# A graph network on one core: the masks and sends of the first edge sort, and the two lists and the way back of the expert layer

**Profile.** How to read it: one execution, slowest core, us unless ns; L and a number is a source line. 1 busy time by engine, 2 the same in 40 slices (tenths; PEclk the granted TensorE clock), 3 DMA queues, 4 the chain that set the end, 5 groups by cost and what they waited for, 6 DMA issues and landing times.

```text
span 1928.5 us, 22491 instructions
## 1 busy us (share of the span) xinstructions
PE 1430.8 (74%) x6268; PEld 942.2 (49%) x6268; DVE 1218.3 (63%) x2839; ACT 579.1 (30%) x1685; POOL 1329.6 (69%) x1333
## 2 busy tenths in 40 slices
PE   5566567878888887669999966767667776668970
PEld 3333245655565555547876434334333333367860
DVE  6999977788888887656424125444444444485544
ACT  0687511146666664133233310000000000053420
POOL 0688577777777777779886637777777777606771
PEclk8799789889999999879999989888876667758995
DMA  4011143445544443301102573333333333313337
GB/s 95 10 32 31 22 106 107 107 104 146 133 117 123 117 117 106 109 4 34 32 2 61 144 226 109 105 106 105 107 105 106 105 105 106 96 54 99 102 102 218
DMA packets 105430, 183.77 MB, mean 95 GB/s; under 512 B 31189, under 2 KB 69544, under 8 KB 105181
## 3 DMA queue, kind: packets, MB, share of 16 engines
q0 software_dynamic: 56384, 134.58, 26.6%
q1 hardware_dynamic: 47617, 45.20, 8.6%
q10 hardware_dynamic: 1308, 2.56, 0.5%
HBM read 151.60 MB, written 30.38 MB: 94 GB/s over the span
## 4 chain that ended last, share of the span: by engine, by line
POOL 34%; PE 26%; DVE 19%; issue 13%; DMA 7%; DVEq 1%; ACT 0%; SPq 0%; POOLq 0%; ACTq 0%
POOL gath L914 31%; DVE hot_c L655 6%; PE ps L955 5%; PE ps L1397 4%; DMA gath<-y_tab,index_b 4%; PE ps L1361 4%; PE ps L1346 3%; DVE hot_r L646 2%; PE ps L1786 2%; PE ps L1797 2%; DMA gath<-h_tab,index_a 1%; DVE gath L994 1%; DVE acc L946 1%; POOL slot_tab_b L742 1%; DMA wide<-y_nodes 1%
## 5 line engine op out<-in xcount | busy, mean ns | idle before, releaser
L955 PE MATMUL ps<-gath,hot 128*125 128x260 f32 (+1 forms) x1808 | 614.4, 476 | 280.1 <-DVE gath L994 100.2
L955 PEld LDWEIGHTS ps<-gath,hot 128*125 128x125 f32 x1808 | 354.4, 221 | 498.9 <-DMA gath<-y_tab,index_b 177.3
L914 POOL DMA_INDIRECT gath<-h_tab,index_a x464 | 445.8, 961 | 150.7 <-issue 136.8
L914 POOL DMA_INDIRECT gath<-y_tab,index_b x440 | 416.1, 946 | 166.9 <-issue 122.5
L946 DVE TENSOR_TENSOR acc<-acc,ps 125x257 f32 (+1 forms) x672 | 284.6, 424 | 317.9 <-PE ps L955 288.9
L687 PE MATMUL ps<-hot_c,pay 125*128 125x440 f16 (+1 forms) x901 | 191.9, 365 | 66.5 <-ACT pay L676 63.1
L742 POOL DMA_INDIRECT slot_tab_b<-sent_word_b,sent_to_b x136 | 167.6, 1232 | 36.3 <-issue 36.3
L732 POOL DMA_INDIRECT slot_tab<-sent_word,sent_to x102 | 130.2, 1277 | 82.3 <-DVE sent_to L494 51.5
L676 ACT ACTIVATE pay<-hot_r,plan_b 125x128 f16<-125x128 f16 x578 | 172.0, 386 | 0.0
L687 PEld LDWEIGHTS ps<-hot_c,pay 125*128 125x128 f16 x901 | 87.1, 100 | 163.6 <-ACT pay L676 84.0
L994 DVE TENSOR_TENSOR gath<-gath,ps 128x1024 f32<-128x1024 f32 x116 | 136.1, 1215 | 0.0
(11 more groups left out here) (366 smaller groups left out, 1914.1 us busy)
## 6 DMA issues: line engine op xcount, KB each, us to landing
y_tab<-ybuf SPq DMA_DIRECT2D x25, 448.0 KB
gath<-h_tab,index_a POOLq DMA_INDIRECT x464, 2.8
gath<-y_tab,index_b POOLq DMA_INDIRECT x440, 2.8
h_tab<-hbuf SPq DMA_DIRECT2D x25, 113.8 KB
xa<-in_x SPq DMA_DIRECT2D x1, 2800.0 KB
xa<-in_x SPq DMA_DIRECT2D x5, 560.0 KB
xn_tab<-acc SPq DMA_DIRECT2D x25, 112.0 KB
out<-xa SPq DMA_DIRECT2D x5, 560.0 KB
```

Of the source, the lines that this page charges most:

```text
L914: p.indirect_dma_start(gath[:, ring(k) + s, 0:width], None, table, bass.IndirectOffsetOnAxis(ap=index[g][:, col:col + 1], axis=0)).then_in ...
L955: ins = t.matmul(ps[0:NP, 4 + q % 2, 0:width], hot[:, s, :], gath[:, s, 0:width], start=(e == 0), stop=(e == n - 1))
```

**Starting point.**

- median of three runs: 1930.99 us (1930.93 to 1933.14)
- the profiled execution: its time, its span: 1930.98 us, 1928.5 us
- busy: PE, DVE, ACT, POOL: 74%, 63%, 30%, 69% of the span
- chain that ended last, by engine: POOL 34%, PE 26%, DVE 19%, issue 13%, DMA 7%
- gathers of attention and relation (L914) in that chain: 31%
- mask instructions of the sorts (L655, L646) in that chain: 6%, 2%

**Task.**

```python
x = x + gat(layernorm(x), src, dst, W, a_l, a_r)
x = x + ffn(layernorm(x), wr, br, w1, b1, w2, b2)       # top 1561 nodes alone
x = x + relation(layernorm(x), src, dst, edge_type, self_W, self_b, rel_W)

def moe(tokens):                                         # the last stage
    probs = softmax(tokens @ router_w.T)
    rw, re = top_k(probs, 2);  rw = rw / rw.sum(-1)
    combine = zeros(N, 8).at[rows, re].set(rw)
    out = tokens
    for e in range(8):
        y = gelu(tokens @ w1[e] + b1[e]) @ w2[e] + b2[e]
        out = out + combine[:, e:e + 1] * y
    return out
x = x + moe(layernorm(x))
```

**Modification.** First sort: 18 steps instead of 19, so that 119 columns are sent. In each chunk of 9 or 8 edges, VectorE makes the weighed row mask of the first 5 or 4 by one instruction each, and ScalarE makes those of the last four alone, as relu(payload - payload x |number - row|). The payload is encoded a little differently for this. The sends of both sorts cover 128 partitions; the three further rows write zero to slots behind the table.

Experts: the choices are in two lists. The first holds all first choices and the second choices of 8 node tiles (40 tiles of 128), the second the rest (24 tiles). Results are stored in list order by plain DMA from SyncE; GpSimd gathers each node tile's two results by index, starting with the gather of expert tile 59. ScalarE weighs each into PSUM and VectorE adds it, the first twelve between expert tiles. The output is stored by tiles. The weights of the experts are worked out within the expert loop.

```diff
@@ -45,7 +45,7 @@
 SORT_N = 17
 SORT_STEPS = EC // SORT_N
 
-A_STEPS = 19
+A_STEPS = 18
 SENT = EC - A_STEPS * SORT_N
 
...
 SEND_FIRST, SEND_NORMED, SEND_FFN = 16, 1, 3
 CHUNKS = ((0, 9), (9, 17))
+
+LIT = (4, 4)
 
 TAIL = E // 128 // GRP
...
 CHOICE_AT = ((1, "up", 2), (1, "up", 6), (2, "up", 1), (2, "up", 4), (2, "up", 7), (2, "down", 1), (2, "down", 3), (3, "up", 2))
-MOE_TILES = (2 * N + EXP * 127) // 128
-MOE_BODY = 14
...
+
+
+EARLY = 8
+PARTS = ((0, NT + EARLY), (NT + EARLY, 2 * NT))
+LISTS = tuple((NP * (hi - lo) + EXP * 127) // 128 for lo, hi in PARTS)
+STARTS = (0, LISTS[0])
+MOE_TILES = sum(LISTS)
+MOE_BODY = 16
 MOE_TURNS = MOE_TILES // MOE_BODY
+Y_BODY = 8
+
+BACK = [(k, t) for t in range(EARLY) for k in range(2)] + [(0, t) for t in range(EARLY, NT)] + [(1, t) for t in range(EARLY, NT)]
+BACK_FIRST = NT + EARLY
+
+BACK_FROM, WEIGHED_FROM = LISTS[0] + 19, LISTS[0] + 12
 W1B = 2 * D + D + 2
-KTH = 32
 
 assert GROUPS * GRP == COLS and COLS_B <= COLS and SORT_STEPS * SORT_N == EC and PSTEPS * CHAINS == EC
-assert 127 * AWAY < N and MOE_TURNS * MOE_BODY == MOE_TILES and B_END + 8 <= GROUPS
+assert 127 * AWAY < N and MOE_TURNS * MOE_BODY == MOE_TILES and LISTS[0] % Y_BODY == 0 and MOE_TILES % Y_BODY == 0 and B_END + 8 <= GROUPS
 assert RANK_PHASE + (PSTEPS + 1) // 2 < B_PHASE
 
...
+        for word, to, columns, n in ((sent_word, sent_to, COLS, SENT), (sent_word_b, sent_to_b, COLS_B, SENT_B)):
+            p.memset(word[:, :], 0)
+            ins = p.iota(to[:, :], [[128, n]], base=128 * columns, channel_multiplier=1)
+        ins.then_inc(pool_ready, 1)
+
     def setup_sync(s):
         ev = lambda v: v.rearrange("(p c) -> p c", c=EC)
...
         low_bits, high_bits = plan["a"][:, 2, :], plan["a"][:, 3, :]
-        v.tensor_scalar(high_bits.bitcast(I32), local_f[:, :], 2.0 * 2 ** 23, 4.0 * 2 ** 23, ALU.mult, ALU.add)
-        v.tensor_scalar(tmp_e[:, :], oth_f["a"][:, :], float(LOW), 15.0 * LOW, ALU.is_ge, ALU.mult).then_inc(vector_step, vn.up())
-        v.wait_ge(vector_step, vn.n)
-        v.scalar_tensor_tensor(bits_a[:, :], oth_f["a"][:, :], 15.0 * 1024, tmp_e[:, :], ALU.add, ALU.add).then_inc(vector_step, vn.up())
-        v.wait_ge(vector_step, vn.n)
-        v.tensor_copy(low_bits, bits_a[:, :].bitcast(F16)).then_inc(planned, 1)
-        v.wait_ge(planned, 1)
-        v.tensor_tensor(sent_word[:, :], low_bits[:, EC - SENT:], high_bits[:, EC - SENT:], ALU.mult)
-        v.scalar_tensor_tensor(sent_to[:, :], plan["a"][:, 0, EC - SENT:], float(COLS), plan["a"][:, 1, EC - SENT:], ALU.mult, ALU.add
+        v.tensor_scalar(tmp_e[:, :], oth_f["a"][:, :], float(LOW), None, ALU.is_ge)
+        v.tensor_scalar(local_f[:, :], local_f[:, :], 2.0, 4.0, ALU.mult, ALU.add).then_inc(vector_step, vn.up())
+        v.wait_ge(vector_step, vn.n)
+        v.scalar_tensor_tensor(bits_a[:, :], tmp_e[:, :], -float(LOW), oth_f["a"][:, :], ALU.mult, ALU.add)
+        v.scalar_tensor_tensor(tmp_e[:, :], tmp_e[:, :], -256.0, local_f[:, :], ALU.mult, ALU.add).then_inc(vector_step, vn.up())
+        v.wait_ge(vector_step, vn.n)
+        v.tensor_scalar(high_bits.bitcast(I32), tmp_e[:, :], 2.0 ** 23, None, ALU.mult)
+        v.tensor_scalar(bits_a[:, :], bits_a[:, :], 15.0 * 1024, None, ALU.add).then_inc(vector_step, vn.up())
+        v.wait_ge(vector_step, vn.n)
+        v.tensor_copy(low_bits, bits_a[:, :].bitcast(F16)).then_inc(vector_step, vn.up())
+        v.wait_ge(pool_ready, SENDS)
+        v.wait_ge(vector_step, vn.n)
+        v.tensor_tensor(sent_word[0:NP, :], low_bits[:, EC - SENT:], high_bits[:, EC - SENT:], ALU.mult)
+        v.scalar_tensor_tensor(sent_to[0:NP, :], plan["a"][:, 0, EC - SENT:], float(COLS), plan["a"][:, 1, EC - SENT:], ALU.mult, ALU.add
                                ).then_inc(words_ready, 1)
+        v.tensor_scalar(turned_bits[:, :], low_bits, -1.0, None, ALU.mult).then_inc(planned, 1)
 
...
+
+    def lit(c):
+        return range(CHUNKS[c][1] - LIT[c], CHUNKS[c][1])
+
+    def edges_vector(v, i, c):
+        if i:
+            v.wait_ge(moved["a"], 2 * (i - 1) + c + 1)
+        for j in range(*CHUNKS[c]):
+            at = i * SORT_N + j
+            if j not in lit(c):
+                v.tensor_scalar(pay[:, 0, j, :], iota_r[0:NP, :], plan["a"][:, 0, at:at + 1], plan["a"][:, 2, at:at + 1],
+                                ALU.is_equal, ALU.mult)
+            v.tensor_scalar(hot_of["a"][:, j, :], iota_c[0:NP, :], plan["a"][:, 1, at:at + 1], plan["a"][:, 3, at:at + 1],
+                            ALU.is_equal, ALU.mult).then_inc(cols_hot["a"], 1)
+
+    def edges_scalar(a, i, c):
+        for j in lit(c):
+            at = i * SORT_N + j
+            ins = a.activation(apart[:, j, :], iota_r[0:NP, :], ACT.Abs, bias=plan["a"][:, 0, at:at + 1], scale=-1.0)
+        ins.then_inc(scalar_step, an.up())
+        if i:
+            a.wait_ge(moved["a"], 2 * (i - 1) + c + 1)
+        a.wait_ge(scalar_step, an.n)
+        for j in lit(c):
+            at = i * SORT_N + j
+            a.activation(pay[:, 0, j, :], apart[:, j, :], ACT.Relu, bias=plan["a"][:, 2, at:at + 1],
+                         scale=turned_bits[:, at:at + 1]).then_inc(rows_lit, 1)
+
+    def edges_tensor(t, i, c):
+        lo, hi = CHUNKS[c]
+        for j in range(lo, hi):
+            t.wait_ge(cols_hot["a"], i * SORT_N + j + 1)
+            if j in lit(c):
+                t.wait_ge(rows_lit, i * sum(LIT) + c * LIT[0] + j - lit(c)[0] + 1)
+            ins = t.matmul(ps[:, 6, 0:COLS], pay[:, 0, j, :], hot_of["a"][:, j, :], start=False, stop=False, skip_group_check=True)
+        ins.then_inc(moved["a"], 1)
+
+
+    def rows_hot_step(v, i, c):
         lo, hi = CHUNKS[c]
         n = hi - lo
         if i:
...
+    def list_rows(v, n):
+        lo, hi = PARTS[n]
+        for j in range(lo, hi):
+            v.tensor_scalar(hot_er[n][:, j - lo, :], iota_r[0:NP, :], slot_row[:, j:j + 1], float(j % NT + 1),
+                            ALU.is_equal, ALU.mult).then_inc(er_hot, 1)
...
     def moe_pool(p):
...
-        for u in range(MOE_BODY):
+        def bring_back(n):
+            k, t = BACK[n]
+            if n == 0:
+                p.wait_ge(back_ready, 1)
+            if n in (0, BACK_FIRST):
+                for j in range(Y_BODY):
+                    p.wait_ge(y_put[j], 16 * ((MOE_TILES if n else LISTS[0]) // Y_BODY))
+            if n >= GRP:
+                p.wait_ge(s_gath[back_slot(n)], slot_filled(back_slot(n), n // GRP - 1))
+            p.indirect_dma_start(back_rows(n, 128), None, y_slots[0 if n < BACK_FIRST else 1],
+                                 bass.IndirectOffsetOnAxis(ap=slot_i[:, k * NT + t:k * NT + t + 1], axis=0)
+                                 ).then_inc(s_gath[back_slot(n)], 16)
+
+        results = iter(range(2 * NT))
+        for u in range(MOE_TILES):
+            if u == LISTS[0]:
+                p.wait_ge(moe_ready, 2)
             gather_x(u)
-        p.wait_ge(moe_ready, 2)
+            if u >= BACK_FROM:
+                bring_back(next(results))
+        for n in results:
+            bring_back(n)
+
+    def moe_sync(s):
         for u in range(MOE_TILES):
-            p.wait_ge(y_done, u + 1)
-            p.indirect_dma_start(y_nodes, bass.IndirectOffsetOnAxis(ap=dest_i[:, u:u + 1], axis=0),
-                                 y_buf[:, u % MOE_BODY, :], None).then_inc(y_put[u % MOE_BODY], 16)
-            if u + MOE_BODY < MOE_TILES:
-                gather_x(u + MOE_BODY)
+            n = int(u >= LISTS[0])
+            at = (u - STARTS[n]) * 128
+            s.wait_ge(y_done, u + 1)
+            s.dma_start(y_slots[n][at:at + 128, :], y_buf[:, u % Y_BODY, :]).then_inc(y_put[u % Y_BODY], 16)
...
+    def scale_result(a, n):
+        k, t = BACK[n]
+        if n == 0:
+            a.wait_ge(back_ready, 2)
+        if n >= 2:
+            a.wait_ge(combined, n - 1)
+        a.wait_ge(s_gath[back_slot(n)], slot_filled(back_slot(n), n // GRP))
+        a.mul(scaled_p(n), back_rows(n, NP), coef[:, k * NT + t:k * NT + t + 1]).then_inc(scaled, 1)
+
+    def combine(v, n):
+        k, t = BACK[n]
+        if n == 0:
+            v.wait_ge(x_added, 2 * NT)
+        else:
+            v.wait_ge(combined, n)
+        v.wait_ge(scaled, n + 1)
+        v.tensor_tensor(flat(xa, t), flat(xa, t), scaled_p(n), ALU.add).then_inc(combined, 1)
```

More of the change, by code:

```diff
@@ L143, in build @@
     xa = base.tile("xa", [NP, NT, D])
+    acc_all = Floor(nc, base.at).tile("acc_all", [128, NT * AW])
     acc = base.tile("acc", [NP, NT * AW])
@@ L246, in build @@
     ybuf = Floor(nc, ybuf_at).tile("ybuf", [NP, U5, REL, D])
-    sent_word_b, sent_to_b = (mid.tile(n, [NP, SENT_B], I32) for n in ("sent_word_b", "sent_to_b"))
+    sent_word_b, sent_to_b = (mid.tile(n, [128, SENT_B], I32) for n in ("sent_word_b", "sent_to_b"))
+    assert mid.at - 4 * 2 * 128 >= low.at
     hi_b, high_b = (mid.tile(n, [128, COLS_B], I32) for n in ("hi_b", "high_b"))
@@ L255, in build @@
     r_t = end.tile("r_t", [128, 2, EXP])
```

(170 more changed lines are left out.)

200 lines of the change are left out of this document (78 added, 122 removed).

**Estimate beforehand.** It took VectorE to bound the first sort, then GpSimd issuing gathers almost to the expert stage. Minus 15 (first sort), 3 or 4 (second sort), 3 (routing) and 5 (experts) were summed to minus 27: 1903 us, range 1886 to 1920.

**Outcome.** The kernel now needs 2.1% less time.

The changed kernel takes 1890.42 us (1886.58 to 1892.08, 8 runs) where the kernel before takes 1931.01 us: a ratio of 0.9788, 95% interval 0.9777 to 0.9798, so 2.1% faster. The prediction was 1903 us, range 1886 to 1920. Its profiled execution spans 1887.2 us, 41.3 less than the 1928.5 of before.

The account below looks back on a forecast made before the run.

Parts of the forecast that it names:

- First sort: First sort: one step less, cheaper row masks and sends of about 1.28 us end it at 215 instead of 230, minus 15.
- The step that failed: First sort: VectorE would finish about 25 us sooner, near 199, ahead of the sends' end at 209.
- Second sort's sends: Second sort: the 16 sends ahead of the next stage save 16 x 0.25 us, minus 3 or 4.
- Routing: Routing: the first list waits for 33 row masks, not 50, minus 3 us.
- Experts: Expert stage: 181 us from the first expert gather instead of 186, minus 5.
- the backlog and the read-back: Expert stage's end: with scatters off GpSimd, its backlog of about 18 us after the last tile and 20 us read-back go.
- The mis-sized term: Expert loop: tiles go from 56 to 64 at 1.98 us each, plus 16 us.
- The way to slower that was named: First sort: sends no faster over 128 partitions, 119 x 1.58 us end it near 251, time about 1938 us; slower 0.08.

Follow-up runs that it names:

- the first half of the change alone: The kernel before with 18 steps, divided row masks and 128-partition sends in both sorts, routing and experts as before: 1916.47 us, ratio 0.9902.

**Why the prediction held, and what it had wrong.**

The time was predicted faster, at 1903 us (range 1886 to 1920), and came out at 1890.4 us, 2.1% below the 1931.0 before. The forecast's terms summed to minus 27 us (1904, written as 1903); the traces show minus 41. The direction and the range held, but one term is right by luck and one is too small by 14 us.

Where the 41 us come from:

- **The first sort, 17.7 us.** The sort waits for VectorE's masks, and the last mask now ends at 211.9 us instead of 227.5: there is one step of 8.70 us less, and each of the other 18 takes 8.27. TensorE's end behind the last mask is 2 us shorter. This holds only with the sends over 128 partitions: with the sends back over 125, and all else as changed, the sort ended at 243.8 us instead of 215.0 and the kernel took 28 us more (1921.7 us, 0.9933 of the kernel before beside it, against 0.9788). It does not show what wider sends do for the old masks: there the sends ended at 216.9 us, 10.6 us before the last mask, and no run has that pair.
- **The experts, 18.8 us.** The gain lies behind GpSimd's last transfer. From its start to the end it was 42.1 us, with a read-back of 20.1 us and then the last sums and stores; now it is 7.1, since each node tile's results are brought back, added and stored as they come. GpSimd's queue did not get shorter: it issues 64 + 50 gathers where it issued 56 gathers and 56 scatters, and its last transfer starts 159.8 us after the first expert gather instead of 143.6 (35.0 less behind it and 16.2 more before it make the 18.8). It stays that short because SyncE issues the 64 stores: with the stores on GpSimd the last result gather came 24.4 us later and the kernel took 25 us more (1916.7 us, ratio 0.9917).
- Routing gives 3.7 us; the rest is small.

Against the forecast's steps:

- **First sort, forecast minus 15, measured minus 17.7 (232.7 to 215.0 us): near, in part by luck.** The forecast had the sends cost 1.28 us each once they cover 128 partitions, end at 209 us and set the end at 215, with VectorE done at 199. The sends were sized right: one every 1.27 us, the last over at 208.4. The step that failed is VectorE's end: 211.9 us, 13 us later, and then it was VectorE that was waited for. The forecast took 223.91 us, where TensorE's last products start, for VectorE's end; the last mask ended at 227.5. And it put a row mask at 0.163 us, from a run of 50 alike masks in the routing. A step of 17 edges took 8.28 us (165.81 to 174.09 us in the trace), and its 17 column masks took 3.25 + 3.02 = 6.27 in the kernel before, so a row mask costs (8.28 - 6.27) / 9 = 0.22 us, and a step saves 0.43 us against 8.70, not 0.9: 8 us over 18 steps. That the time came out near all the same is luck: VectorE's path happened to end together with that of the sends, at 212.
- **The hold-up by the sends** was no term of the forecast. Without the sends the sort ended 14.7 us earlier, and a step took 7.29 us. The steps of before already had it in their 8.70 us.
- **The page's chain misleads here.** It gives the changed sort to the sends (6% of the span). With 19 steps and 17 fewer columns to send, the sends ended 21 us earlier and the attention gathers still began 5.5 us later: VectorE was the one waited for.
- **Second sort's sends, forecast minus 3 or 4: not seen in the time.** The 16 sends ahead of the next stage did get 4 us shorter together (24.7 to 20.6 us from the first to the last of them). But the whole stretch from them to the relation gathers, 312.3 us before and 310.5 after, took 310.5 to 312.5 in the six traces with sends over 128 partitions, and 312.0 with sends over 125 in the changed kernel. The 1.8 us lie within that spread; what takes the 4 us back was not looked into.
- **Routing, forecast minus 3, measured minus 3.7 (61.9 to 58.1 us from the last relation gather to the first expert gather).** The shorter first list does it, as said: its 33 row masks take 5.37 us where 50 took 8.14.
- **Experts, forecast minus 5, measured minus 18.8: the largest miss.** The terms as written (plus 16 for eight tiles, minus 18 and 20 for the backlog and the read-back, plus 21 for 17 gathers) make minus 1, not minus 5, before the put, the landing and the store. Behind the last tile they are near: minus 17 of them against 20.7 measured (52.0 to 31.3 us), with 17 gathers at 1.25 us in it. With the choices cut 25 and 25, so that 25 gathers follow the last store, the kernel took 7 us more (1897.4 us), and the stage 9.0, which confirms what this tail is made of. The mis-sized term is the loop: it was charged 8 tiles of 1.98 us, 16 us, and took 1.9 us more. The old loop ran at 2.25 us a tile. It stood 4.8 us at tiles 13 to 15, where VectorE took 3.0 us to load the next addresses. Among the last 20 tiles TensorE waited 5.2 us for gathers, since GpSimd needs 1.26 us for the gather of a tile and 1.30 for its scatter, 2.56 beside TensorE's 1.98, and one more load of addresses took 3.2 us. By an estimate, at 1.98 us the 56 tiles would have taken about 119 us (10 to the first result, 55 x 1.98) instead of 133.7. The new loop runs at 1.99 us, so 64 tiles take 135.6 us. That pace does not need the stores off GpSimd: with plain stores issued by GpSimd (0.6 us each) the loop still took 2.00 us a tile. VectorE's loads of addresses took 1.1 us each in the changed kernel and up to 3.6 before (3.4 with the first half of the change alone); no run shows why.
- **The way to slower that was named**, sends no cheaper over 128 partitions, did not come, and its price was right in kind: with sends over 125 the sort ended at 243.8 us (251 had been said, at 1.58 us a send; it was 1.52), later than the 232.7 of before. Every saving in the masks would have been lost. The time would not have been 1938 us, though: that kernel is still 0.7% faster than the one before, by its expert half.

That the two halves of the change don't lean on each other was measured: the first half alone took 18.7 us off (1916.5 us, ratio 0.9902, known to 3 us), where the table gives it 17.7 + 1.8 - 0.7 = 18.8, and left the last stage at 186.1 us. In the expert half, with the two lists, the late gathering and the sums out of PSUM but the stores on GpSimd, the stage took 194.0 us, more than the 185.7 of before; so the stores' move is needed for any of the gain. How the other three share the rest was not measured.

**What to carry to other kernels.**

Count the transfers that one queue must issue, with their period, and set them beside each stage's compute: here a gather and a scatter of 2.56 us beside 1.98 us of TensorE's work a tile. Then look at what runs after the queue's last transfer: here that was 42 us, and the change won by filling it, although the queue itself ends later. Before charging extra tiles in full, look at how far apart the tiles are now; a loop that waits for something else has room for them. Where two engines feed one wait, ask the timeline which of them came last, since the chain can follow the other one.

**What the runs showed of the hardware.**

An indirect DMA of one word per partition occupies GpSimd for 0.967 us over 128 partitions and 1.190 us over 125 (medians, the same masks beside them), so the smaller one is 23% dearer. Such DMAs also hold VectorE up: masks of 125 x 464 fp16 to bf16 take 0.38 to 0.42 us with no such DMA, up to 0.59 us beside those over 128 partitions, up to 0.82 beside those over 125; over the whole sort 119 sends of 128 partitions cost VectorE 14.7 us, 0.12 us a send in the mean. Of the 306 masks of the changed kernel 86 took over 0.5 us; each started 0.45 to 0.57 us after a send did, and no send held more than one.

On this, the Trainium skill's page SBUF — State Buffer, section Who interferes with whom, says that VectorE's two-port fast modes, which `tensor_scalar` can enter, and GpSimd contend for a shared pair of ports by an exclusive lock, which one holds for its whole instruction while the other is blocked. The traces agree that they interfere, by 0.19 us or 0.41 us for a mask held longest; they don't show one blocked for the other's whole instruction, since a send is busy for 0.97 or 1.19 us. The Trainium skill's page DMA: Bandwidth & Descriptors, section Why a DMA increments its semaphore by 16 and not by 1, says that a DMA is spread over the largest number of engines up to 16 that divides the slowest dimension of both its sides. By this rule 128 partitions give 16 and 125 give 5. No run here shows the number of engines; that a send landed 2.1 us after its issue over 128 partitions and 2.6 us over 125 is in line with it. Why GpSimd itself is busy longer over 125 no run shows.

A plain DMA of 128 x 1 KB from GpSimd takes it about 0.6 us with no gap before it, the indirect one 0.95 with a gap of 0.3.
